# Unread TensorE products added at the end of one feed-forward and ahead of the first weight transposes of the causal attentions

**Profiler page.** One profiled execution on the slowest core, in us unless ns is written; L12 is line 12 of the kernel. 1 busy time (PEld: TensorE's weight loads), 2 busy tenths in 40 slices (PEclk: granted clock), 3 DMA queues, 4 the chain that ended last, 5 costly groups with the idle time before them and its releaser, 6 DMA issues. The chain is left out here.

```text
span 1503.5 us, 41460 instructions
## 1 busy us (share of the span) xinstructions
PE 1428.3 (95%) x18060; PEld 1113.8 (74%) x18060; DVE 874.6 (58%) x1634; ACT 676.5 (45%) x1005; POOL 664.4 (44%) x480
## 2 busy tenths in 40 slices
PE   7899899999999998889998999999999999898998
PEld 4584688888888876676666888888888779755566
DVE  6953666676766617876557666666666153476112
ACT  4544454555555434552114555554554334355221
POOL 1207666475756100734965755666571036121001
PEclk9999999999999999999997999999999999999999
DMA  7244244534553022115031454244530120163202
GB/s 167 93 113 107 73 114 109 127 84 94 117 122 97 9 99 78 50 63 130 21 83 47 105 127 102 67 109 105 121 73 11 57 75 0 62 256 116 78 25 67
DMA packets 56868, 133.64 MB, mean 89 GB/s; under 512 B 17276, under 2 KB 34236, under 8 KB 55952
## 3 DMA queue, kind: packets, MB, share of 16 engines
q1 hardware_dynamic: 55920, 129.15, 33.0%
q0 software_dynamic: 768, 1.84, 0.4%
HBM read 87.54 MB, written 5.51 MB: 62 GB/s over the span
## 5 line engine op out<-in xcount | busy, mean ns | idle before, releaser
L1909 DVE TENSOR_REDUCE latent_parts<-latent_psW 128x1 f32<-128x500 f32 x630 | 382.9, 672 | 212.1 <-PE latent_psW L1771 209.6
L1886 ACT ACTIVATE latent_w<-latent_psS 125x896 f32<-125x896 f32 x384 | 340.3, 918 | 292.2 <-PE latent_psS L1805 170.7
L1821 PEld LDWEIGHTS latent_psO<-latent_val,latent_w 125*64 125x64 f32 x10752 | 326.6, 138 | 37.4 <-issue 26.3
L1821 PE MATMUL latent_psO<-latent_val,latent_w 125*64 125x65 f32 x10752 | 348.4, 223 | 0.4 <-issue 0.3
L1771 PE MATMUL latent_psW<-latent_keys,latent_qh 64*128 64x500 f32 x630 | 186.9, 415 | 0.9
L1799 PE MATMUL latent_psS<-latent_qh,latent_keys 64*125 64x448 f32 x768 | 182.5, 414 | 2.4 <-ACT latent_w L1886 1.6
L1116 POOL TENSOR_TENSOR latent_rawT<-latent_rawT,latent_ropeT 128x1000 f32<-128x1000 f32 x48 | 110.3, 2324 | 135.2 <-DMA latent_rawT<-in_ctx_cols 101.5
L1805 PE MATMUL latent_psS<-latent_ql,latent_keys 64*125 64x448 f32 x768 | 158.8, 364 | 0.3 <-issue 0.3
L1802 PE MATMUL latent_psS<-latent_qh,latent_keys 64*125 64x448 f32 x768 | 158.4, 364 | 0.0
L1771 PEld LDWEIGHTS latent_psW<-latent_keys,latent_qh 64*128 64x128 f32 x630 | 95.9, 185 | 46.4 <-DVE latent_parts L1909 25.9
L1018 POOL TENSOR_TENSOR latent_ql<-latent_q,latent_qh 128x448 fp32r<-128x448 f32 x32 | 36.6, 1144 | 151.7 <-PE latent_psS L1805 148.5
(11 more groups left out here) (438 smaller groups left out, 2360.7 us busy)
## 6 DMA issues: line engine op xcount, KB each, us to landing
latent_keys<-latent_keys SPq DMA_DIRECT2D x96, 375.0 KB, 4.9
latent_rawT<-in_ctx_cols SPq DMA_DIRECT2D x32, 375.0 KB, 7.1
latent_rawT<-in_ctx_cols SPq DMA_DIRECT2D x64, 187.5 KB, 7.2
latent_raw<-in_ctx SPq DMA_DIRECT2D x32, 375.0 KB
experts_wgu<-in_L_gu SPq DMA_DIRECT2D x8, 1024.0 KB, 15.3
ffn_wdn<-in_L_dn SPq DMA_DIRECT2D x8, 512.0 KB, 8.4
latent_lanes<-in_L_lanes SPq DMA_DIRECT2D x32, 96.0 KB, 3.5
latent_ropeT<-in_rope_kT SPq DMA_DIRECT2D x4, 750.0 KB, 10.5
```

Source lines behind the costliest of these rows:

```text
L1821: last = pe.matmul(sums[r:r + 64, c, :], w[(b * KT + t) % UNREAD][:, queries_of(c, r):queries_of(c, r) + 64], val[b % 2][:, t, :], start=( ...
L1886: act.activation(w[(b * KT + t) % UNREAD][:, :].rearrange("p (h n) -> p h n", h=2), psS[0:KP, t % 2, :, 0:GH], ACT.Exp).then_inc(exp_done, 1)
L1909: dve.tensor_reduce(parts[:, m, j:j + 1], psW[:, x % 3, 0:THIRD], X, ALU.max).then_inc(max_ready, 1)
```

**Starting point.**

| what | value |
|---|---|
| median of three runs | 1505.09 us |
| the profiled execution, its own time | 1505.27 us |
| its span | 1503.5 us |
| granted TensorE clock, mean of the span | 0.983 |
| TensorE matmul busy | 1428.3 us (95%) |
| VectorE busy | 874.6 us (58%) |
| ScalarE busy | 676.5 us (45%) |
| last products of the feed-forward of layer 2 begin | 1301.1 us |
| layer 3's attention, first product to last turned weights | 1306.5 to 1366.7 us |

**Reference program.**

```python
def causal_attention(q, latent, Wq, Wkv, Wout):      # layers 0 and 3, 16 heads
    k, v = split(latent @ Wkv.T)
    w = softmax(mask((q @ Wq.T) @ k.T / sqrt(HD)))
    return (w @ v) @ Wout.T

def hadamard_feed_forward(x):                         # layer 2
    x = fwht(x * SU_ug)
    h = silu(x @ W_gate.T * scale_g) * (x @ W_up.T * scale_u)
    return fwht(h * SU_dp) @ W_down.T * scale_dp
...
x = x + tanh(g_xattn[l]) * attention(layernorm(x), ctx)
x = x + tanh(g_ffn[l]) * feed_forward(layernorm(x))
```

**Patch.** It adds 6 unread products ahead of the transposes of tile 5 (in the step of the last tile), 6 ahead of those of tile 6 and 10 ahead of those of tile 7 at the end of layer 2's feed-forward, and 12 ahead of the first `turn_weights` in each of the two causal attentions. They write PSUM banks that hold nothing needed at that point, and wait for nothing.

```diff
@@ -622,6 +622,8 @@
                     if p < NP:
                         scores(p)
                         expand_values(p)
+                    if p == 2:
+                        keep_busy(pe, g, ps_t[:, 0, 0:128], 12)
                     if 2 <= p < NP + 2:
                         turn_weights(p - 2)
                     if p == NP + 1:
@@ -2563,8 +2565,12 @@
                     last.then_inc(y_done, 1)
                     if t >= 2:
+                        if t == NT - 1:
+                            keep_busy(pe, g, ps_g[:, 0, 0:128], 6)
                         norm.tensor_tile(pe, t - 2)
+                keep_busy(pe, g, ps_g[:, 0, 0:128], 6)
                 norm.tensor_tile(pe, NT - 2)
+                keep_busy(pe, g, ps_g[:, 0, 0:128], 10)
                 norm.tensor_tile(pe, NT - 1)
```

**Predicted.** TensorE works in order, so products cost their overrun of its pauses and pay only by holding the clock at 1.00. Costs +2.6, +0.8, +0.8 and gains -2.0, -2.2 sum to 0.0 us: 1504.7 us, 8 in 10 between 1501.9 and 1507.8.

**Outcome.** Run time went up by 1.0%.

The kernel with the change took 1520.35 us (median of five runs, 1518.15 to 1523.37), the kernel before 1504.73 us (1502.22 to 1507.79). The ratio is 1.010 with a 95% interval of 1.0085 to 1.0115: slower by about 15 us, where 1504.7 us had been forecast. The profiled execution took 1518.15 us, its span is 1516.3 us against 1503.5 us.

A forecast was written before the change was run, and what follows sets the result against it.

The forecast's parts named there:

- the 22 products at the end of the feed-forward: End of layer 2's feed-forward: 4.9 us of products start tile 7's transposes, the barrier and layer 3 2.6 us later.
- 12 products overrun the pause ahead of the first turned weights: Both causal attentions: 2.7 us of products in a 1.63 us pause, plus some 0.2 us drain, cost 0.8 us each.
- the clock is held over the barrier: Start of layer 3: first four records take half of 3.75 us; 1.8 us come back, about 0.2 us more behind them.
- the named danger: Clock falls anyway over the barrier's 2.04 us pause, all 4.2 us paid: 1509.3 us; slower by over 0.2% had chance 0.12.
- layer 3's turned weights get back 2.2 us: Layer 3's attention: spread of 37.5 us against layer 0's 35.3 us, the difference put down to lost clock and expected back.
- sum of 0.0 us: Feed-forward end and both attentions: +2.6 + 0.8 + 0.8 - 2.0 - 2.2 us, costs and gains cancelling.
- No later wait absorbs or adds to it that I can see: Rest of the kernel: the 0.0 us sum was taken to reach the end unchanged, with nothing added for later waits.

**Why the prediction was wrong.**

The main cause of the measured 15 us: the change puts 48 more instructions of TensorE (12 products in layer 0's attention) ahead of the two latent attentions. TensorE's instructions come in DMA packets of 256. In the latent attentions, while they load data for the next sequences, one packet in seven waits 4 to 5 us behind some 1 MB of keys and columns that are on their way, and lands when TensorE is about to need it. Before the change its edge lay in layer 1 among slow score products, and the instructions in hand lasted long enough but for two short stops; 48 places on, it lies in a row of value products at 16 ns an instruction, and TensorE stands still for up to 1.9 us, eleven times. Matmul idle time ahead of the value products went from 0.4 to 13.0 us, and the two attentions from 378.2 and 376.9 us to 387.8 and 381.6 us, 14.3 us in all; some 2 us of it are the extra drop of the clock behind one pause. The rest of the span is 1.5 us shorter, and that is the clock, too, and not the change: the drops between the two attentions differ from execution to execution (over the nine profiled kernels that stretch took 263 us at a mean granted clock of 0.961 and 267 to 268 us at 0.943). The stage behind layer 1's attention (windows before and after, clock third from the right) has one before and none after:

```profile
551.00:562.00 11.00, 11.00 (x45) 8.71 (x44) 2.80 (x9) 1.27 (x3) 0.00 (x0) 0.84 0.92 316
...
561.00:572.00 11.00, 11.00 (x54) 9.02 (x53) 3.75 (x12) 1.20 (x3) 0.00 (x0) 1.00 0.91 316
```

The cause is shown from both sides. With 48 instructions that cost no time, and nothing else of the change, the kernel took 1519.61 us; with the 12 products and 208 further instructions, 256 in all, 1505.41 us; with the whole change and half of the columns' data left out, 1503.64 us.

Point by point:

- The forecast said that the 22 products at the end of the feed-forward cost 2.6 us. They cost 2.5 us, read from the last product to the last transposes. Right.
- It said that 12 products overrun the pause ahead of the first turned weights by 0.8 us in each attention. They start 0.9 us later in both. In layer 0 only 0.2 us of it are left at the last turned weights: the forecast charged 0.8 us, and most was made good behind it.
- It said that the clock is held over the barrier, worth 2.0 us. In the trace of the change the clock stays at 1.00, and from the first product of layer 3 to the scores it takes 11.3 us instead of 13.3 us. Right. Of the five profiled kernels with these products four show this; in the fifth (the whole change, with a load delayed) the named danger came, in part: the clock fell there for 3.4 us, and the first four records took 3.59 us. In all four without them the clock was at 0.50 there and the four records took 3.75 us.
- It said that layer 3's turned weights get back 2.2 us, as it put the difference from layer 0 down to a drop of the clock that the products would prevent. The spread shrank by 2.9 us: 0.7 us as in layer 0, where the late start is made good, and 2.2 us for the drop. But this drop is no trait of the kernel without the products. Three other kernels leave the end of that feed-forward and layer 3 as they were, and all three were profiled without it, their turned weights spread over 35.4 us (35.3 us in layer 0 before). One of them, with the 12 products of layer 0 and 208 further instructions, shows (the turned weights, and the window over them):

```profile
L594 PE MATMUL xattn_ps_t<-all_ident,xattn_scores x64: 272/273/333, 1330.3 to 1365.7; 128*128 128x128 f32 x64
...
1330.30:1365.70 35.40, 30.29 (x416) 20.75 (x422) 32.16 (x45) 20.91 (x40) 9.52 (x5) 1.00 0.32 120
```

  So this term was read from a single execution and credited to the change; that the trace of the change bears it out is luck.
- Its sum of 0.0 us for these places fits the two traces within about 1 us, but by that luck. From the last product of y to the end the kernel before took 202.3 us, the three kernels just named 201.0 to 201.1 us, and the five with the products 202.2 to 203.1 us: against kernels without the second drop, the products at the end of the feed-forward and in layer 3 cost 1 to 2 us. The timed runs without the 12 products of layer 0 lie 3 us above the kernel before (ratio 1.0021, interval 1.0011 to 1.0031). So the local effect is a small loss; what the rest of those 3 us is stays open.
- The step that failed is "No later wait absorbs or adds to it that I can see". The wait existed and could be seen: in the trace of the kernel before, five of the six late packets of layer 1 land only 0.2 to 2.1 us before TensorE wants them, it takes some 1.3 us more until their first instruction runs, and at the first two edges it already stops for 1.26 and 0.7 us. The sum counted the time of added instructions and took their number as free: a term put at nothing, which measured 13 to 15 us (with the 12 products of layer 0 alone the kernel took 1518.40 us against 1505.30 us).

The Trainium skill, "Runtime: NRT & Kernel Launch", section "Instruction fetch mechanics", says that instructions are refilled in 16 KiB blocks of 256 by a DMA queue of the engine's own, fetched while the current block runs. The trace agrees on size and moment: packets of 16.4 KB, and where no burst of loads is in front, a start 0.6 to 1.2 us behind the crossing of an edge (the packet ahead of each late one in layer 1). The same section calls the cost of an edge "mostly hidden"; here it is so for six packets in seven, and for the seventh it measured 1.5 to 1.9 us in layer 1, so the measurement decides.

That the packet's wait comes from the data on their way is shown by its falling from 5.3 to 1.6 us with half of the columns left out. Why the rows, a load issued 1 us ahead of the crossing, were for the most part served behind the packet and not before it, is not shown.

**What to carry to other kernels.**

An added instruction costs its time and also its place: in a long unrolled program it moves every later packet edge, and where a packet comes late, an edge in a row of very short instructions costs microseconds in code that nobody touched. So before adding or removing instructions of a full engine, look for idle time put down to "issue" in its short instructions, and for stretches where the DMA engines are full; compare the untouched stages first when a time moves and the touched ones don't explain it. A test is cheap: add as many instructions as are missing to a whole packet in a pause, and see whether the loss goes.

A drop of the clock that one trace shows may be missing from the next of the same code. Before a gain is forecast from preventing it, look for it in a second profiled execution.

**What the runs showed of the hardware that was not expected.**

- A packet of instructions on its own queue waited 5.3 us while the data queue held the DMA engines at 100.4%, and 1.6 us with the data halved. After it had landed, the value products went on only some 1.35 us later (302.98 to 304.33 us); in the kernel before it was 1.3 us at the same packet (299.21 to 300.52 us).
- 104 bfloat16 products of 64 columns (208 instructions), put into a pause on top of the 12 products of layer 0, ran in 3.21 us, and the kernel took the time of the kernel before (ratio 0.9997).
- Taking away half of the columns' data made the latent attention of layer 1 2.3 us shorter than in the kernel before (375.9 against 378.2 us). This fits the short stops of the kernel before at the edges of its late packets, 2.6 us in all in that attention: it paid a little for late packets too.
